# Folded weights ahead of the first mixing, single-pass transposes, more matmuls counted, and another order of the last two tiles

**Trace summary.** The page is one execution under the profiler, slowest core; times in us unless marked ns, Lnnn a source line. Parts: engine busy times, 40 slices in busy tenths (PEclk is TensorE's granted clock), DMA queues, the critical chain, the costliest instruction groups (busy, mean ns, idle before and its releaser), DMA issues. The chain is left out here.

```text
span 489.5 us, 8674 instructions; the slowest of 8 cores (487.2 to 489.5 us)
## 1 busy us (share of the span) xinstructions
PE 466.8 (95%) x2287; PEld 350.7 (72%) x2287; DVE 413.4 (84%) x2951; ACT 183.3 (37%) x405; POOL 179.4 (37%) x261
## 2 busy tenths in 40 slices
PE   3999999999999999999969999999999999999995
PEld 2668888888999988888656554444886857777573
DVE  5787988889888888888799599999899868876994
ACT  1426545022422240521462341311014827655345
POOL 4624544044433350441443260000000638901993
PEclk9999999999999999999979999999999999999998
DMA  6999500000000000000000000000000001600002
GB/s 163 342 325 282 87 1 2 1 2 1 2 1 1 2 3 1 2 1 2 0 1 3 0 1 1 0 1 2 0 2 1 1 1 26 103 0 1 1 2 86
DMA packets 12081, 17.77 MB, mean 36 GB/s; under 512 B 2560, under 2 KB 9216, under 8 KB 12032
## 3 DMA queue, kind: packets, MB, share of 16 engines
q1 hardware_dynamic: 9072, 14.58, 9.9%
q0 software_dynamic: 1792, 1.58, 2.0%
q10 hardware_dynamic: 1168, 1.07, 0.9%
HBM read 14.59 MB, written 1.05 MB: 32 GB/s over the span
## 5 line engine op out<-in xcount | busy, mean ns | idle before, releaser
L573 PE MATMUL ps<-arena,lstm_weights 128*128 128x256 f32 (+3 forms) x774 | 153.3, 350 | 1.3 <-ACT arena L938 0.9
L573 PEld LDWEIGHTS ps<-arena,lstm_weights 128*128 128x128 f32 x774 | 126.9, 190 | 12.4 <-issue 1.0
L953 ACT ACTIVATE arena<-ps,w_bias 128x256 f32<-128x256 f32 (+2 forms) x126 | 46.6, 447 | 91.2 <-PE ps L573 77.0
L573 PE MATMUL ps<-arena,w 128*128 128x512 f32 x128 | 55.7, 594 | 0.0
L573 PEld LDWEIGHTS ps<-arena,w 128*128 128x128 f32 x128 | 24.1, 190 | 29.9 <-issue 29.9
L877 ACT ACTIVATE arena<-ps 128x1024 f32<-128x1024 f32 x18 | 18.4, 1021 | 64.3 <-PE ps L573 64.3
L432 POOL TENSOR_TENSOR arena<-arena 128x256 f32<-128x256 f32 (+2 forms) x18 | 11.6, 642 | 81.6 <-ACT arena L953 81.6
L1350 DVE RECIPROCAL rc<-pivot 128x24 f32<-128x24 f32 x124 | 37.5, 303 | 0.0
L1187 DVE TENSOR_SCALAR ps<-ps 128x1 int32<-128x1 int32 x62 | 10.4, 167 | 30.8 <-PE ps L519 30.6
L454 POOL TENSOR_SCALAR neg_mean<-row_sums 128x4 f32<-128x4 f32 x4 | 1.0, 244 | 91.6 <-ACT x L887 91.6
L1677 POOL TENSOR_TENSOR b_pro_low<-b_srcT,b_at_low 128x512 fp32r<-128x512 f32 x24 | 24.2, 1038 | 24.4 <-DVE b_at_low L2128 23.4
(11 more groups left out here) (465 smaller groups left out, 1095.3 us busy)
## 6 DMA issues: line engine op xcount, KB each, us to landing
lstm_weights<-in_WihT SPq DMA_DIRECT2D x4, 1024.0 KB, 11.7
lstm_weights<-in_WhhT SPq DMA_DIRECT2D x3, 1024.0 KB, 21.0
w<-in_L_W SPq DMA_DIRECT2D x1, 2048.0 KB, 24.7
w<-in_L_W SPq DMA_DIRECT2D x1, 1024.0 KB, 25.6
out<-lstm_weights SPq DMA_DIRECT2D x4, 256.0 KB, 2.5
x<-in_x ACTq DMA_DIRECT2D x2, 256.0 KB, 5.2
x<-in_x SPq DMA_DIRECT2D x2, 256.0 KB, 6.6
w_g<-in_Wg ACTq DMA_DIRECT2D x2, 256.0 KB, 8.8
```

Source lines behind the costliest of these rows:

```text
L573: ins = nc.tensor.matmul(out, lhsT, rhs, **flags)
L953: return a(GATE[:, (LSTM + u) % SLOTS, q, 0:n], gate_ps(LSTM + u, q, n), func, bias=bias[:, b:b + 1])
```

**Old kernel.**

- time, median of 3: 492.3 us (491.76 to 493.72)
- the profiled execution's own time: 491.26 us
- its span, slowest of 8 cores: 489.5 us (cores: 487.2 to 489.5)
- TensorE busy: 466.8 us, 95%
- VectorE busy: 413.4 us, 84%
- ScalarE busy: 183.3 us, 37%
- GpSimd busy: 179.4 us, 37%
- stage of layers 0 and 1 ends at: about 399 us

**Reference program.**

```python
# x: [128, 64, 256], adj: [64, 64], symmetric pattern
# layer 0: two graph convolutions, then LSTMs over windows of 1, 2, 3, 4 nodes
h = relu(einsum('ts,bsh->bth', adj, x @ Wg0 + bg0))
h = relu(einsum('ts,bsh->bth', adj, h @ Wg1 + bg1))
for p in range(1, 5):
    h[:, windows' last nodes] = lstm_last(Wih[p-1], Whh[p-1], bih[p-1], bhh[p-1], windows of p nodes)
x = layernorm(x + h)
# layer 1: three convolutions, node weighting adj * adj
h = relu((adj * adj) @ (x @ W1)); h = relu((adj * adj) @ (h @ W2)); h = (adj * adj) @ (h @ W3)
x = layernorm(x + h)
# layer 2: in the eigenbasis of the normalised Laplacian of adj (64 x 64)
_, U = eigh(L_norm(adj))
h = relu((U.T @ x) @ W1 + b1) @ W2 + b2
x = layernorm(x + U @ h)
# layer 3: graph attention over 512 edges, 4 heads
e = leaky_relu(Xq[src] + Xq[dst]) . a + log(A0[src, dst]);  attn = softmax over each source's edges
x = layernorm(x + segment_sum(attn * Xv[dst], src) @ W_out.T)
```

**Modification.** The matmul counter learns of more work: bank openings and the rank matmuls count columns through a new `due`, and 512-wide matmuls are split for a due small matmul before the LSTM too. The budgets are other ones. The folded layer 2 and 3 weights (`WCU`) come ahead of the first mixing of layer 1 (`WXU`, was `WX`), which waits for normalised tiles one at a time; the edge columns (`COLS`) come between its halves. The transposes of x are `transpose` instructions in place of matmuls by the identity. The two last query tiles move from behind the eigenvectors into them, and the eigenvalue counting has one wide comparison where it had two. In the last loop the values of tile 6 come inside the node matrices of tile 7, and tiles 6 and 7 are scaled by VectorE and stored one by one.

```diff
+FIRST_REFLECT_COLS = 1250
+RANK_COLS = 1300
-SETUP_COLS = 13800
-POINT_COLS = 3450
+SETUP_COLS = 16600
+POINT_COLS = 1750
-FACTOR_COLS = 17000
+FACTOR_COLS = 17300
...
-                    last = g.tensor_scalar(X[:, q, :], X[:, q, :], nmean[:, q:q + 1], rstd[:, q:q + 1], ALU.add, ALU.mult)
-                last.then_inc(S.norm_sb[0], 1)
+                    g.tensor_scalar(X[:, q, :], X[:, q, :], nmean[:, q:q + 1], rstd[:, q:q + 1], ALU.add, ALU.mult)\
+                        .then_inc(S.norm_sb[0], 1)
...
+            def due(cols):
+
+                left[0] -= cols
+                if left[0] <= 0:
+                    left[0] = next(eigen, 1 << 30)
+
...
                 last.then_inc(opened, 1)
+                due(BANK // 2)
...
-            serve(REFLECT_COLS)
+            halving[0] = True
+            serve(FIRST_REFLECT_COLS)
...
+            due(RANK_COLS)
             pe.wait_ge(S.lstm_in, 16 * (2 * MAX_SKIP - 1))
...
-            pe.wait_ge(S.w1_in, 48)
-            pe.wait_ge(S.blocks_made, 2)
-            for h in range(2):
-                out = slot(WX + h)
-                pe.wait_ge(S.norm_sb[h], 1)
-                mix_nodes(out, X, range(2), bdw, True, 4 * h).then_inc(S.filled, 1)
-
-            out = slot(COLS)
...
             pe.wait_ge(S.centre_made, 2)
             pe.wait_ge(S.w23_in, 16 * L23_DMAS)
             out = slot(WCU)
...
             last.then_inc(S.filled, 1)
+
+            pe.wait_ge(S.w1_in, 48)
+            pe.wait_ge(S.blocks_made, 2)
+            out = slot(WXU[0])
+            for t in range(HALF):
+                pe.wait_ge(S.norm_sb[0], t + 1)
+                for c in range(2):
+                    last = mm(out[:, c, t * P:(t + 1) * P], X[:, t, c * P:(c + 1) * P], bdw[:, :], start=True, stop=True)
+            last.then_inc(S.filled, 1)
+
+            out = slot(COLS)
...
+            out = slot(WXU[1])
+            pe.wait_ge(S.norm_sb[1], 1)
+            mix_nodes(out, X, range(2), bdw, True, HALF).then_inc(S.filled, 1)
...
-                        last = mm(out[:, c, t * P:(t + 1) * P], X[:, 4 * h + t, c * P:(c + 1) * P], ident[:, :],
-                                  start=True, stop=True)
+                        last = nc.tensor.transpose(out[:, c, t * P:(t + 1) * P], X[:, 4 * h + t, c * P:(c + 1) * P],
+                                                   ident[:, :])
+                        due(P // 2)
...
# ScalarE: drain of WCU, then the second half's norm
-            norm_scale(1)
             empty(SORT, E.YT[:, 1, :].rearrange("p (b e) -> p b e", b=2), ACT.Copy)
-            for h in range(2):
-                empty(WX + h, WXT[:, :, h * HN:(h + 1) * HN], ACT.Copy)
...
+            norm_scale(1)
+            empty(WXU[0], WXT[:, :, 0:HN], ACT.Copy)
...
+            empty(WXU[1], WXT[:, :, HN:2 * HN], ACT.Copy)
...
# tridiagonal_vectors, VectorE
-    link(v.tensor_tensor(cnt[:, :], rc[:, :], under, ALU.add))
...
-        link(v.tensor_tensor(tri.found[r, :, :], cnt[r, q].rearrange("p (o s) -> p o s", o=1)
...
+        link(v.tensor_tensor(cnt[r, 0:SECTIONS // 2], rc[r, q], under[r, q], ALU.add), wait=(half == 1))
+    link(v.tensor_tensor(tri.found[:, :, :], cnt[:, 0:SECTIONS // 2].rearrange("p (o s) -> p o s", o=1)
...
     v.tensor_scalar(Zs[:, ::-1], Z[:, :], sign, None, ALU.mult).then_inc(S.tr_in, 1)
+    last_query(TILES - 2)
     dve.wait_ge(S.tr_out, 5)
     v.tensor_copy(Z2[:, :], E7[rows, 128:128 + P]).then_inc(S.tr_in, 1)
+    last_query(TILES - 1)
     dve.wait_ge(S.tr_out, 6)
...
# layers_2_3, SyncE, GpSimd, TensorE, ScalarE, VectorE
+            stores = [slice(t, t + 2) for t in range(0, TILES - 2, 2)] + [slice(t, t + 1) for t in (TILES - 2, TILES - 1)]
...
-                    g.tensor_tensor(shift[:, u], mv[:, u, 0], rstd[:, u], ALU.mult).then_inc(rstd4_ready, 1)
+                    if n < ON_DVE_FROM:
+                        pool.wait_ge(pool_own, n + 1)
+                        g.tensor_tensor(shift[:, u], mv[:, u, 0], rstd[:, u], ALU.mult).then_inc(rstd4_ready, 1)
...
                 for c in range(CH):
+                    if (t, c) == (TILES - 1, 1):
+                        values(t - 1)
...
-                if 1 <= t <= TILES:
+                if 1 <= t <= TILES and t != TILES - 1:
                     values(t - 1)
...
+            for t in range(TILES + ON_DVE_FROM - 2):
+                if t == TILES - 1:
+                    mixed_values(t - 1)
+                    node_matrix(t)
...
+            for u in range(ON_DVE_FROM, TILES):
+                dve.wait_ge(pool_own, u + 1)
+                dve.wait_ge(var4_ready, u + 1)
+                v.tensor_scalar(OUT[:, u, :], XR[:, u, :], mv[:, u, 0:1], rstd[:, u:u + 1], ALU.add, ALU.mult)\
+                    .then_inc(last_out_sb, 1)
```

More of the change, by code:

```diff
@@ L81 @@
 SORT = TOK + 2
[L82 to L85, removed]
+WCU = SORT + 1
+COLS = WCU + 2
+WXU = (WCU + 1, WCU + 3)
+S1U = WCU + 4
 AA = S1U + 4
@@ L556, in _ @@
             eigen = eigen_matmuls()
-            left, lstm = [1 << 30], [False]
+            left, halving = [1 << 30], [False]
             def mm(out, lhsT, rhs, **flags):
@@ L566, in mm @@
                 part = w * rhs.shape[2] if outer else w
-                if lstm[0] and n > P and left[0] <= part and not flags["start"]:
+                if halving[0] and n > P and left[0] <= part and not flags["start"]:
                     low, high = (rhs[:, 0:w, :], rhs[:, w:, :]) if outer else (rhs[:, 0:w], rhs[:, w:])
@@ L661, in _ @@
             pe.wait_ge(S.first_nodes_sb, 1)
-            lstm[0] = True
             for u in range(0, NU, 2):
@@ L708, in _ @@
                             .then_inc(S.filled, 1)
-            lstm[0] = False
+            halving[0] = False
             for h in range(2):
@@ L760, in _ @@
             last.then_inc(S.filled, 1)
+            pe.wait_ge(S.w1_in, 48)
[7 more added lines that the diff above has]
+            out = slot(COLS)
+            pe.wait_ge(S.emptied, SORT + 1)
+            for q in range(2):
+                for c in range(CH):
+                    last = nc.tensor.matmul(out[:, 0, q * CH + c:q * CH + c + 1],
+                                            E.YT[0:1, 1, q * EDGES + c * P:q * EDGES + (c + 1) * P], hh.ones[0:1, 0:1],
+                                            start=(q == 0 and c == 0), stop=(q == 1 and c == CH - 1))
+            last.then_inc(S.filled, 1)
+            out = slot(WXU[1])
+            pe.wait_ge(S.norm_sb[1], 1)
+            mix_nodes(out, X, range(2), bdw, True, HALF).then_inc(S.filled, 1)
             for h in range(2):
@@ L763, in _ @@
                     out = slot(S1U + 2 * h + j)
-                    pe.wait_ge(S.emptied, WX + h + 1)
+                    pe.wait_ge(S.emptied, WXU[h] + 1)
                     for t in range(2):
@@ L971, in _ @@
             norm_squares(1)
-            norm_scale(1)
             empty(SORT, E.YT[:, 1, :].rearrange("p (b e) -> p b e", b=2), ACT.Copy)
-            for h in range(2):
-                empty(WX + h, WXT[:, :, h * HN:(h + 1) * HN], ACT.Copy)
-            act.wait_ge(S.filled, COLS + 1)
-            a(E.ecol[:, :, :].rearrange("p q c -> p (q c)"), banks(COLS)[:, 0, 0:2 * CH], ACT.Copy)\
-                .then_inc(S.emptied, 1)
             act.wait_ge(S.filled, WCU + 1)
@@ L982, in _ @@
             a(W2T[:, :, :], banks(WCU)[:, :, D + HIDDEN:], ACT.Copy).then_inc(S.emptied, 1)
+            norm_scale(1)
+            empty(WXU[0], WXT[:, :, 0:HN], ACT.Copy)
+            act.wait_ge(S.filled, COLS + 1)
+            a(E.ecol[:, :, :].rearrange("p q c -> p (q c)"), banks(COLS)[:, 0, 0:2 * CH], ACT.Copy)\
+                .then_inc(S.emptied, 1)
+            empty(WXU[1], WXT[:, :, HN:2 * HN], ACT.Copy)
             for h in range(2):
@@ L1005, in _ @@
                 a(out[:, :], banks(unit)[:, 0, 0:V_AT - A_AT], ACT.Copy).then_inc(S.emptied, 1)
-            act.wait_ge(S.norm_sb[0], 1)
+            act.wait_ge(S.norm_sb[0], HALF)
             seed_residual(X2, 0)
@@ L1028, in _ @@
                 if h == 0:
-                    act.wait_ge(S.norm_sb[0], 2)
+                    act.wait_ge(S.norm_sb[0], 2 * HALF)
                 else:
@@ L1145, in _, with last_query @@
                 reflect(nc, dve, S, hh, ident, E7, ps[:, 6:8, :], tick, after, k)
[L1146 to L1149, removed]
+            def last_query(t):
+                dve.wait_ge(S.scale_sb, 2)
+                dve.wait_ge(S.filled, XWQU + 2)
                 v.tensor_scalar(XWQ[:, t, :], banks(XWQU + 1)[:, 1, t % 2 * D:(t % 2 + 1) * D], rstd[:, t:t + 1], None,
                                 ALU.mult).then_inc(S.last_sb, 1)
+            tridiagonal_vectors(nc, dve, S, hh, tri, ident, E7, tick, after, link, keep, last_query)
 CONSTS = 12
@@ L1276, in __init__, with tridiagonal_vectors @@
         self.QT2, self.Z2 = sb("QT2", [N, P]), sb("Z2", [N, P])
-def tridiagonal_vectors(nc, dve, S, hh, tri, ident, E7, tick, after, link, keep):
```

(58 more changed lines are left out.)

**After the run.** The kernel now needs 4.0% more time.

The changed kernel takes 512.2 us (511.7 to 512.4, 5 runs) against 492.3 us before: a ratio of 1.0404, 95% interval 1.0365 to 1.0443. The forecast was 486.0 us, range 483.2 to 489.8. The ratio compares fast runs; one of the five runs of the kernel before took 517.4 us.

A forecast was written before the change was run, and what follows sets the result against it. Up to 399 us the later of TensorE's dense stream and VectorE's serial eigenvector chain was taken to bound the kernel, from there both. 492.3 - 5.2 (before 399 us) - 1.2 (tail) = 485.9, about 486.0 us, likely 483.2 to 489.8.

The forecast's parts named there:

- the term for the clock: TensorE from 243 to 262 us, granted clock 0.82: a little gain counted inside the 3.5 us for filled waits.
- strongest way to a slower time: Reflections before 399 us: VectorE's chain already the limit, TensorE stalls, split matmuls cost extra; 493 us, no separate chance given.
- The waits for the norm: TensorE, 243 to 262 us: folded weights fill waits for the normalised halves, mixing starts at the first tile; 3.5 us.
- Placement of the small matmuls: VectorE's chain waits 2.69 and 2.86 us for two placed matmuls; new counting and budgets take most of 2.86 us away.
- The last query tiles: End of the eigenvector stage: two query tiles costing the chain 0.88 us behind everything go into its waits.
- The start of layer 2: VectorE's chain at 399 us comes 4 to 6.5 us earlier, say 5.2 us.
- The transposes: Single-pass transposes take perhaps half of 3.93 us off TensorE, which runs ahead by then, so this counts little.
- The tail: After the last layers' serial stretch loses a 0.72 us value block and 0.60 us ScalarE output: about 1.2 us gained.

**Why the prediction was wrong.**

**The main cause: a clock hold, not a wait.** The forecast was 486.0 us and the time is 512.2 us. In every one of 13 runs of the changed kernel, in two sessions, one to three pairs of cores have a lowered clock. In each of the ten such cores that were profiled, the granted TensorE clock is 0.81 from 262.5 to 264.8 us on, for 161 to 162 us; such a stretch is called a hold here, and a pair of cores is called held when its mean granted clock is below 0.97. A held core takes 509.7 us, one without the hold 484.5 us (medians), and the slowest core is the time. The kernel before has held pairs too, but seldom: 14 of 188 pairs of cores, in 13 of 47 runs, against 28 of 52 in 13 of 13.

The Trainium skill, "TensorE: Matmul & The Clock Gate", section "Seeing it yourself", describes a peak-current limiter that takes a die to 13/16 of the clock, some 5 to 20 us after a third core on it starts dense matmuls, and holds it there while the load lasts, and calls it current-driven. The level agrees with the 0.81 of the traces, and the onset roughly, if it is counted from the first 512-wide product: 4.5 to 6.8 us after it. Three things differ, and there the runs decide. TensorE was busy for some 223 of 226 us from 14 to 240 us on each profiled core of the changed kernel, and no hold came in that time. Not a die but a pair of cores was taken, even alone (2 of 8 runs in the second session had a single pair). And the hold ended after 161 to 162 us, although TensorE stayed 99% busy (69.2 of 70 us) at the full clock behind it. That the cause is the current is not shown here.

**The step that failed: the term for the clock.** The prediction gave TensorE's closed waits 3.5 us, "with a little for the clock", since the granted clock of that stretch was 0.82. So the clock stood in its sum as a small gain. It had no term for a clock that falls when TensorE is given more to do, and the runs showed one: 0.81 for 161 to 162 us, which costs a core 25 us. Its strongest way to a slower time was another one (VectorE's chain as the limit, and split matmuls that cost extra), at 493 us. Of that nothing is seen: from 14 to 240 us TensorE is busy for 223.5 us in the median core of either kernel, and undisturbed cores are faster than before.

**What in the change brings the hold.** Only two parts act before the hold begins: the order between the LSTM and the 512-wide products of layer 1, and the counting ahead of it with the split matmuls and the budgets. Transposes, last queries and the tail come later and are excluded by time. With the old order put back alone the kernel took 492.5 us, with 2 of 40 pairs held. With the new order alone on the kernel before it took 494.6 us, 2 of 20 held; with the larger setup budget added, 495.4 us, none of 20. With both parts together 28 of 52 pairs were held, and 31 of 52 with one of two fillers added to them in TensorE's light stretch. So the two parts together bring it, and either alone does not bring it more often than the kernel before has it. Ten one-column matmuls just ahead of the first 512-wide product, added to the changed kernel, brought 493.2 us and 1 of 28; 32 of them brought 503.5 us and none of 16. Eight float32 matmuls of 192 columns, which delay the 512-wide products too (to 259.2 to 260.5 us, against 257.9 to 264.9 us with the ten) but keep TensorE at work, left 513.4 us and 17 of 28. So light work ahead of the heavy products, with what comes with it, prevents the hold, and a later start of them does not. One thing that comes with it: the clock was still at 0.50 in the first of those products, until 2.9 to 5.8 us after their start in 16 of 16 profiled cores, against 2.5 us at most in the changed kernel; which of the two protects, the light work or the half clock, is open.

**What was ruled out, and what stays open.** A drop to half clock just ahead of the 512-wide products looked like the trigger, as 6 of 10 held cores, and one at least of each held pair, had it. With the light stretch made dense no profiled core had it, and all seven runs were still held: it is not needed. Nor does it suffice, as 5 of the 6 undisturbed profiled cores had it too. A dense stream alone is not enough either: with the new order and the larger budget TensorE was busy for 17.00 of 17 us from 253 to 270 us and kept the full clock. What the earlier counting adds is not shown. It puts VectorE's chain about 3.5 us further ahead (its first read after the reflections came at 241.0 to 244.1 us, median 242.1 us, and at 244.8 to 246.2 us, median 245.6 us, with the new order and the larger budget alone) and moves the 512-wide products against it. Whether the combined load of the engines or a meeting of the cores in time decides was not tried. The spread of the cores alone does not tell it: counted from each core's own start, the 512-wide products began within 3.5 us of each other over the eight cores with the 32 small matmuls, which had no hold, and within 4.2 us in a profiled run of the changed kernel that had.

**The terms, on cores without the hold.** The forecast gain was 6.4 us; the measured one is 3.8 us (488.3 to 484.5 us, medians of the cores without a hold on the chip that ran both kernels). So the sum was too large even without the hold.

- The waits for the norm, 3.5 us expected: from 243 to 262 us TensorE is busy for 17.66 us in place of the 14.76 us that the prediction started from, 2.9 us more. Over the eight cores of each profile the medians are 17.7 and 15.3 us, so 2.4 us came, and 1.08 us of waiting for ScalarE's half stayed.
- Placement of the small matmuls: the second wait fell from 2.86 to 0.80 us, as expected. The first stayed, 3.09 in place of 2.69 us. The chain finished its reflections earlier, but the gain turned into a wait for a matmul that the larger budget keeps back. The counting brings little without the new order: undisturbed cores took 487.8 us with the old order put back alone, against 488.5 us before.
- The last query tiles moved into waits, as expected (twice 0.47 us).
- The start of layer 2, 5.2 us earlier expected, is where the sum was mis-sized. It comes at 392.0 to 397.2 us on the six undisturbed profiled cores, median 394.8 us. Before, it was 399.3 us on the slowest core, which the 5.2 us were reckoned from, but 397.5 us in the median of the eight. So this stage gave 2.8 us.
- The transposes took 2.11 in place of 3.93 us and a wait of 0.87 us for ScalarE came in their place, off the chain: right.
- The tail: from the start of layer 2 to the end it is 89.0 us in the median of those six cores, in place of 90.5 us in the median of the eight before, so 1.5 us against the 1.2 expected.

**What to carry to other kernels.**

Before you close TensorE's idle time in a program that already keeps eight cores near 95% busy, look at spans and granted clock core by core, not only at the slowest: a gain of 4 us on each core was lost sixfold in a hold on some of them. If two cores with the same program differ by 25 us, compare the granted clock in windows before any wait. A few one-column matmuls ahead of the heaviest products are a cheap trial; here ten of them cost some 5 us a core and took away a hold of 25 us, and the kernel was still no faster than before (493.2 us against 491.5 us). And a term taken from the slowest core's trace promises too much when the other cores are 1 to 3 us ahead of it.

**What the runs showed of the hardware.**

- A granted clock of 0.81 is a level of its own beside 1.00 (2.4 GHz) and 0.50 (1.2 GHz). It comes to two cores together (0 and 1, 2 and 3, 4 and 5, 6 and 7): in the listed clocks of 109 runs no pair was split. Its length was the same for both cores of a pair and 161 to 162 us in each of 18 held cores profiled, whatever ran when it ended. Runs that were not profiled had other cases too: seven pairs with a mean clock of 0.82 to 0.91 and spans of 520 to 561 us, and four with 0.96 and about 497 us. What their clock did is not shown.
- A core can be held though its own clock was 1.00 up to then, after a half-clock spell of its partner alone, or of neither.
- Tiny matmuls are not cheap, and less so at half clock: ten of one column and one row took 2.4 us in cores at full clock and 4.4 us in cores at 0.50 of the same run, and 32 took 13.8 us at 0.50; with these the clock stayed at 0.50 for up to 24 us.
- Filling a wait with bf16 matmuls of a mostly zero operand (six of 512 columns, 1.5 us) did not keep the clock from falling to 0.50 in any of eight cores. Eight float32 matmuls of 192 columns on real data, spread over the stretch before it, did in all eight; which difference between the two counts (place, amount or data) was not tried.
